# The bias of a routed layer from unsplit fp32 operands, in four 64x64 blocks of the TensorE array

**Trace summary.** One profiled execution on the slowest core, in us unless ns is written; L12 is line 12 of the kernel. 1 busy time (PEld: TensorE's weight loads), 2 busy tenths in 40 slices (PEclk: granted clock), 3 DMA queues, 4 the chain that ended last, 5 costly groups with the idle time before them and its releaser, 6 DMA issues.

```text
span 598.6 us, 11239 instructions
## 1 busy us (share of the span) xinstructions
PE 566.4 (95%) x3675; PEld 485.7 (81%) x3675; DVE 474.9 (79%) x942; ACT 256.2 (43%) x601; POOL 211.6 (35%) x127
## 2 busy tenths in 40 slices
PE   0688999999999999999999999999999999999995
PEld 0567888889888888888888888888888988888884
DVE  7867877888779887798778887798868987776775
ACT  4157433664265623654345632655226533332110
POOL 3300234443342445333343443413453332323424
PEclk9999999999999999999999999999999999999998
DMA  6268899999998999999989999989999999999743
GB/s 225 70 209 287 274 350 359 342 360 342 326 327 304 331 358 359 316 338 325 342 308 342 363 358 330 322 306 336 333 358 317 326 329 353 347 342 345 260 180 141
DMA packets 69784, 186.14 MB, mean 311 GB/s; under 512 B 8708, under 2 KB 40708, under 8 KB 57604
## 3 DMA queue, kind: packets, MB, share of 16 engines
q1 hardware_dynamic: 69764, 185.89, 89.4%
HBM read 151.14 MB, written 34.73 MB: 311 GB/s over the span
## 4 chain that ended last, share of the span: by engine, by line
PE 86%; DVE 7%; DMA 4%; issue 2%; ACT 1%; SPq 0%; DVEq 0%
PE y L1166 33%; PE y L1177 26%; PE bank_t L1219 9%; PE bias_p L1262 5%; PE bias_p L1264 5%; PE bank_s L1119 2%; DVE ph_int L685 2%; DMA us<-in_x_rev 2%; PE bank_s L1249 2%; PE bank_t L1238 2%; DMA toe<-filters 1%; PE bank_t L1228 1%; DVE zs L670 1%; DMA filters<-k_parts 1%; DVE zs L869 1%
## 5 line engine op out<-in xcount | busy, mean ns | idle before, releaser
L401 POOL TENSOR_TENSOR zs<-zs,xs 128x1024 f32<-128x1024 f32 x62 | 148.3, 2392 | 269.0 <-DVE zs L933 205.6
L1166 PE MATMUL y<-u_hi,toe 128*128 128x512 f32 x744 | 200.4, 345 | 0.0
L1166 PEld LDWEIGHTS y<-u_hi,toe 128*128 128x128 f32 x744 | 130.9, 189 | 10.0
L1166 PE MATMUL y<-u_lo,toe 128*128 128x384 f32 (+1 forms) x372 | 128.2, 353 | 0.0
L1177 PE MATMUL y<-u_hi,toe_g 128*128 128x512 f32 x480 | 119.0, 321 | 0.0
L1177 PEld LDWEIGHTS y<-u_hi,toe_g 128*128 128x128 f32 x480 | 85.6, 189 | 4.9
L878 DVE TENSOR_TENSOR zs<-y,mask 128x512 f32<-128x512 f32 x68 | 46.7, 687 | 41.7 <-PE y L1166 41.7
L933 DVE TENSOR_TENSOR zs<-zs,bias_p 128x1024 f32<-128x1024 f32 x62 | 75.3, 1214 | 5.1 <-PE bias_p L1264 5.1
L848 DVE TENSOR_TENSOR u_lo<-us,u_hi 128x2048 fp32r<-128x2048 f32 x32 | 77.3, 2416 | 0.9 <-ACT u_hi L497 0.9
L1177 PE MATMUL y<-u_lo,toe_g 128*128 128x512 f32 x240 | 77.1, 321 | 0.0
L497 ACT ACTIVATE u_hi<-us 128x2048 fp32r<-128x2048 f32 x32 | 61.4, 1917 | 34.9 <-PE y L1177 32.5
(11 more groups left out here) (159 smaller groups left out, 785.2 us busy)
## 6 DMA issues: line engine op xcount, KB each, us to landing
us<-in_x_rev SPq DMA_DIRECT2D x32, 1024.0 KB, 9.1
toe_g<-filters SPq DMA_DIRECT2D x32, 1024.0 KB, 11.4
xs<-in_x SPq DMA_DIRECT2D x32, 1024.0 KB, 11.1
toe<-filters SPq DMA_DIRECT2D x31, 1024.0 KB, 7.1
out_dram<-zs SPq DMA_DIRECT2D x31, 1024.0 KB, 5.8
toe_f<-filters SPq DMA_DIRECT2D x60, 256.0 KB, 9.1
filters<-k_parts SPq DMA_DIRECT2D x32, 34.0 KB
out_dram<-zs SPq DMA_DIRECT2D x2, 512.0 KB, 2.7
```

The lines of the kernel that those rows point to most:

```text
L401: nc.gpsimd.tensor_tensor(zs[k % 4][:, cs, :, :], zs[k % 4][:, cs, :, :], xs[k % 2][:, cs, :, :], ALU.add).then_inc(final, 1)
L1166: ins = nc.tensor.matmul(y[j][:, lo:hi, :], tiles[k % 2][:, part, d * P:(d + 1) * P], u[:, lo - d:hi - d, j, :], start=(n == 0), stop=(n = ...
```

**Old kernel.**

| | before |
|---|---|
| device time, median of 3 | 600.61 us (600.34 to 601.12) |
| the profiled execution | 600.7 us, its span 598.6 us |
| TensorE (PE) busy | 566.4 us, 95% |
| VectorE (DVE) busy | 474.9 us, 79% |
| ScalarE (ACT) busy | 256.2 us, 43% |
| GpSimd (POOL) busy | 211.6 us, 35% |
| DMA engines' share | 89.4%, 311 GB/s |
| granted TensorE clock, mean | 0.997 |
| chain of waits | PE 86%, DVE 7%, DMA 4%, issue 2% |

**Task.**

```python
# x (128, 64, 1024): batch B, channels H, length L; E = 64 experts, TOP = 8
y = irfft(rfft(x, 2L) * rfft(K, 2L))[..., :L] + x * D      # a long convolution, one filter K per channel
y = y * (arange(L) < length[:, None])[:, None, :]
flat = y.reshape(-1, 1024)                                  # a token is one (batch, channel) pair
scores = softmax(flat @ router_weight.T + router_bias)
topk_w, topk_idx = top_k(scores, 8)
w_dense = scatter(topk_w)                                   # (T, 64), eight weights a row
out = x + flat * topk_w.sum(-1) + w_dense @ expert_bias     # the last term is "the bias" here
```

**Modification.** The bias and the weight sum are computed from unsplit fp32 weights and table. A bias chunk is two matmuls of 64 rows x 64 columns (side 0 and 1 of the output's partitions); even chunks take the upper 64 partitions of table and weights, odd chunks the lower 64, so four blocks of the array are addressed. The weight sum is two matmuls of 128 x 64 with a table of 0.5 (the weights stand twice). The subtractions for the low parts of weights and table are gone. On TensorE, a group's filter rows and weight transposes move from behind the odd part of the convolution's second channel to directly ahead of the bias' second half. The last group's bias is one call per channel.

```diff
-        weight_t = sb("weight_t", [P, 2 * B], F32R)
+        weight_t = sb("weight_t", [P, 2 * B])
+            nc.gpsimd.memset(halves[:, :], 0.5)
...
-                if there(g - 1):
-                    low_weights(g - 1)
...
             def weight_sums(g):
+                bias_free(g, 0)
...
-                nc.tensor.matmul(wsum_p, ones[:, :], weight_t[:, :], start=True, stop=True)\
-                  .then_inc(wsum_mm, 1)
+                for side in range(2):
+                    ins = nc.tensor.matmul(wsum_p[side * E:(side + 1) * E, :], halves[:, 0:E], weight_t[:, :],
+                                           start=True, stop=True)
+                ins.then_inc(wsum_mm, 1)
...
                 for q in range(2):
                     for odd in range(2):
-                        cols = bass.ts(4 * half + 2 * q + odd, P)
-                        nc.tensor.matmul(bias_p[:, odd, q, :], ebt_hi[:, cols], weight_t[:, :],
-                                         start=True, stop=False)
-                        ins = nc.tensor.matmul(bias_p[:, odd, q, :], ebt_lo[:, cols], weight_t[:, :],
-                                               start=False, stop=True)
+                        rows = slice(odd * E, (odd + 1) * E)
+                        for side in range(2):
+                            at = (4 * half + 2 * q + odd) * P + side * E
+                            ins = nc.tensor.matmul(bias_p[side * E:(side + 1) * E, odd, q, :], ebt[rows, at:at + E],
+                                                   weight_t[rows, :], start=True, stop=True)
                 ins.then_inc(bias_mm, 1)
...
+                if there(g - 2):
+                    bias_free(g - 2, 1)
+                if there(g + 2):
+                    filters_of(g + 2, it, k + 2)
+                if there(g - 1):
+                    weights(g - 1)
                 if there(g - 2):
                     bias(g - 2, 1)
                 if paired(g):
                     odds(g, it, k, 1)
                 else:
                     convolve(g, it, k, 1, 0)
-                if there(g + 2):
-                    filters_of(g + 2, it, k + 2)
-                if there(g - 1):
-                    weights(g - 1)
...
-            def last_bias(j, half):
+            def last_bias(j):
...
+                for n in range(HALF):
+                    for bank in range(2):
+                        rows = slice(bank * E, (bank + 1) * E)
+                        for side in range(2):
+                            at = (HALF * bank + n) * P + side * E
+                            ins = nc.tensor.matmul(y[j][side * E:(side + 1) * E, HALF * bank + n, :],
+                                                   ebt[rows, at:at + E], weight_last[rows, cols], start=(j == 0),
+                                                   stop=True, skip_group_check=(j == 1))
```

More of the change, by code:

```diff
@@ L109, in build @@
         ebt = sb("ebt", [P, L])
-        ebt_hi = sb("ebt_hi", [P, L], F32R)
-        ebt_lo = sb("ebt_lo", [P, L], F32R)
         ident = sb("ident", [P, P])
         ones = sb("ones", [P, P], F32R)
+        halves = sb("halves", [P, E])
         logit_t = sb("logit_t", [P, 2 * B])
@@ L123, in build @@
         weight2 = sb("weight2", [P, 2, 2, E])
-        weight_t = sb("weight_t", [P, 2 * B], F32R)
-        weight_last = sb("weight_last", [P, 2 * B], F32R)
+        weight_t = sb("weight_t", [P, 2 * B])
+        weight_last = sb("weight_last", [P, 2 * B])
         md = sb("md", [P, 5, H])
@@ L225, in build @@
         weight_mm = sem("weight_mm")
-        weight_hi_ready = sem("weight_hi_ready")
         weight_t_ready = sem("weight_t_ready")
-        expert_hi_ready = sem("expert_hi_ready")
-        expert_lo_ready = sem("expert_lo_ready")
         wsum_mm = sem("wsum_mm")
@@ L579, in _ @@
             act.wait_ge(consts_loaded, 112)
-            nc.scalar.activation(ebt_hi[:, :], ebt[:, :], ACT.Copy).then_inc(expert_hi_ready, 1)
             round_filter(1)
@@ L619, in group @@
                         act.wait_ge(bias_mm, 2 * (g - 1))
-                    nc.scalar.activation(weight_t[:, :], weight_p, ACT.Copy).then_inc(weight_hi_ready, 1)
+                    nc.scalar.activation(weight_t[:, :], weight_p, ACT.Copy).then_inc(weight_t_ready, 1)
             run(act, group, G)
@@ L639, in last_weights @@
                 nc.scalar.activation(weight_last[:, j * B:(j + 1) * B], last_weight_p[j], ACT.Copy)\
-                  .then_inc(weight_hi_ready, 1)
+                  .then_inc(weight_t_ready, 1)
             act.wait_ge(weight_mm, G - 1)
             act.wait_ge(bias_mm, 2 * (G - 2))
-            nc.scalar.activation(weight_t[:, :], weight_p, ACT.Copy).then_inc(weight_hi_ready, 1)
+            nc.scalar.activation(weight_t[:, :], weight_p, ACT.Copy).then_inc(weight_t_ready, 1)
             last_logits(0)
@@ L912, in weigh @@
                                                ALU.is_equal, ALU.mult).then_inc(kept_step, 1)
[L914 to L918, removed]
             def scale(g, k, half):
@@ L970, in last_weigh @@
                   .then_inc(weights_ready, 1)
[L972 to L977, removed]
             def last_scale(j, c0, c1):
@@ L1018, in group @@
                     split(g + 1, k + 1)
[L1019 to L1022, removed]
                 if there(g - 1):
@@ L1075, in _ @@
             weigh(G - 2)
-            low_weights(G - 2)
             masked(*last, 0, 1)
@@ L1086, in _ @@
             masked(*last, 1, 1)
-            last_low_weights(0)
             last_scale(0, HALF, NC)
@@ L1094, in _ @@
             last_mix(0, HALF, NC, 1, 1)
-            last_low_weights(1)
             last_mix(0, 0, HALF, 2, 1)
@@ L1099, in _ @@
             last_scale(1, 0, HALF)
-            last_mix(1, 0, HALF, 4, 3)
+            last_mix(1, 0, HALF, 4, 2)
         @block.tensor
@@ L1240, in weights, with bias_free @@
                 ins.then_inc(weight_mm, 1)
+            def bias_free(g, half):
+                if not (isinstance(g, int) and g == 0 and half == 0):
+                    pe.wait_ge(mixed, 2 * g + half)
             def weight_sums(g):
+                bias_free(g, 0)
                 if not (isinstance(g, int) and g == 0):
@@ L1349, in last_weight_sum @@
                 pe.wait_ge(weight_t_ready, G + j)
-                nc.tensor.matmul(last_wsum_p[j], ones[:, :], weight_last[:, j * B:(j + 1) * B], start=True, stop=True)\
-                  .then_inc(wsum_mm, 1)
+                for side in range(2):
+                    ins = nc.tensor.matmul(last_wsum_p[j][side * E:(side + 1) * E, :], halves[:, 0:E],
+                                           weight_last[:, j * B:(j + 1) * B], start=True, stop=True)
+                ins.then_inc(wsum_mm, 1)
             def place_x():
@@ L1359, in place_x @@
                     ins = nc.tensor.matmul(y[1][:, cs, :], ident[:, :], xs[(G - 1) % 2][:, cs, 1, :], start=True,
-                                           stop=False)
+                                           stop=True)
                 ins.then_inc(x_placed, 1)
-            def last_bias(j, half):
+            def last_bias(j):
                 pe.wait_ge(weight_t_ready, G + j)
                 cols = slice(j * B, (j + 1) * B)
[L1367 to L1374, removed]
+                for n in range(HALF):
+                    for bank in range(2):
+                        rows = slice(bank * E, (bank + 1) * E)
+                        for side in range(2):
+                            at = (HALF * bank + n) * P + side * E
+                            ins = nc.tensor.matmul(y[j][side * E:(side + 1) * E, HALF * bank + n, :],
+                                                   ebt[rows, at:at + E], weight_last[rows, cols], start=(j == 0),
+                                                   stop=True, skip_group_check=(j == 1))
+                ins.then_inc(bias_mm, 1)
             last = (G - 1, G // UNROLL - 1, UNROLL - 1)
@@ L1380, in _ @@
             convolve(*last, 0, 0, begin=6)
+            bias_free(G - 3, 1)
             logits(G - 2, UNROLL - 2)
@@ L1391, in _ @@
             convolve(*last, 1, 1, end=3)
+            bias_free(G - 2, 1)
             last_tokens(0)
@@ L1398, in _ @@
             last_tokens(1)
-            last_bias(0, 0)
-            last_bias(0, 1)
+            last_bias(0)
             place_x()
@@ L1403, in _ @@
             last_weight_sum(1)
-            last_bias(1, 1)
-            last_bias(1, 0)
+            last_bias(1)
 def kernel(x, itok_B_78_3631, L0_cond_log_dt, L0_cond_C, L0_cond_log_A_real, L0_cond_A_imag, L0_cond_D,
```

**Forecast.** TensorE was taken to bound the steady part; -0.12 + 0.33 + 0.15, about +0.35 us a group times 31, is +11 us, the tail -3: 600.6 + 11 - 3 = 608.6, rounded to 608 us, range 594 to 622.

**Outcome.** The kernel now needs 6.1% more time.

| | before | after |
|---|---|---|
| device time, median | 600.68 us (600.34 to 601.12) | 637.35 us (637.07 to 637.62) |
| ratio | | 1.061 (95%: 1.0591 to 1.0628) |
| PE busy | 566.4 us, 95% | 588.8 us, 93% |
| DVE busy | 474.9 us, 79% | 460.3 us, 72% |
| chain of waits | PE 86%, DVE 7% | PE 70%, DVE 21% |

The kernel became 36.7 us slower. The forecast was slower too, by 7, with a range that ended at 622 us.

A forecast was written before the change was run, and what follows sets the result against it.

The forecast's parts named there:

- the bias' matmuls alone, two halves: Steady groups on TensorE: each bias half falls from 0.94 to 0.88 us, saving 0.06, or 0.12 us a group.
- TensorE sets the time, what VectorE loses buys nothing: Steady part, 200 to 500 us: TensorE busy 299.11 of 300.00 us, VectorE 246.23, so dropping the low-weights subtraction gains nothing.
- Four blocks run at once, as two do in the logits: Bias half of 16 unsplit fp32 records: at the logits' pace of about 0.22 us a pair, 4 x 0.22 = 0.88 us.
- the rival in which row blocks don't overlap: Bias halves: 0.8 us more in each of 62 halves, about 655 us; chance one in ten.
- One or two changes of block shape a group come in: TensorE's steady groups: changes between matmul shapes cost about 0.1 us each, entered in the sum as +0.15 us a group.
- The weight sum goes from 0.11 to 0.44: Weight sum in each group on TensorE: becomes about two pairs of fp32 records, +0.33 us a group.
- The tail gains 3 us: Kernel's end: sixteen split matmuls per channel become fewer array rounds and two VectorE subtractions leave the chain, about -3 us.
- The strongest way to the other side: Shape changes cost nothing, weight sum hides under the logits' last pair; bias saves 4 us, tail 3: 594 us.

**Why the prediction failed.**

Two steps failed. The prediction had no term for the new place of the filter rows, where TensorE waits for VectorE, and it took the changes of block shape at 0.15 us a group, where 0.61 was measured. These are the two parts of the 36.7 us, of about equal size, and each was measured by a run.

**The filter rows stand where they must wait: 17.1 us.** With nothing but the filter rows put back behind the odd part of the convolution, the changed kernel took 620.25 us in place of 637.35. Ahead of the bias' second half they wait for VectorE's second scaling, since they are written into the bank that the weight sum lies in. In two groups of four VectorE works on the next filters' tables before that scaling, and TensorE idles 1.23 us and 0.6 us. Six rounds of the loop at 1.3 + 0.7 us are 12 us, the first group of the loop adds 0.8 and the start of the kernel 2.0 (the first logits begin at 50.24 us, at 48.21 with the rows put back). Another 1.3 us come from one group in each round that takes 18.17 in place of 17.95. Together that is 16.1 us, of 16.5 by which the spans of the two profiled executions differ. The move of filter rows and transposes together, on the kernel before, cost 27.4 us. The two costs don't add: the order alone 27.4, the block form with the filter rows back 19.6, and both 36.7, not 47. A likely reason, not tested apart: in the changed kernel TensorE itself is slower and VectorE has lost a subtraction of 0.43 us a group, so less of the wait shows. The block form with both filter rows and transposes at their old place was not run.

**The block form costs TensorE 0.69 us a group: 19.6 us.** That is what is left with the filter rows put back. Its 28 groups of the loop take 17.95 us each, where a group of the kernel before took 17.26 and every fourth 0.3 more for a wait that is now gone: 17.5 us. The start adds 0.8, the last six bias halves with the work around them 2.5, and the tail gives 0.6 back. The 0.69 splits as follows, in the timeline of that run against a group of the kernel before with no wait:

| term, us a group | forecast | measured |
|---|---|---|
| the bias' matmuls alone, two halves | -0.12 | -0.15 (2 x 0.865 against 2 x 0.94) |
| weight sum with the logits before it | +0.33 | +0.21 (2.31 against 2.10) |
| changes of block shape around the bias | +0.15 | +0.61 |
| sum | +0.35 | +0.67 (0.69 from group to group) |

Point by point:

- *TensorE sets the time, what VectorE loses buys nothing.* Nearly right for VectorE's subtraction: in the kernel before the logits waited for VectorE's masking six times, 1.3 us in all, and with the filter rows put back that wait is gone. It was wrong as a ground to look at TensorE's pace only: VectorE at 82% was not the bound, but in some groups its order put work just ahead of what TensorE would now wait for.
- *Four blocks run at once, as two do in the logits, so a half of the bias is 0.88 us of matmuls.* Right. With the filter rows put back and each half computed twice, the kernel took 673.63 us in place of 620.25, and sixteen more records cost 0.865 us. So the rival in which row blocks don't overlap, a tenth of the chances, is out; by its own terms it would have been 658 us, not 655. The Trainium skill, "TensorEngine Tiling (Array Packing)", Key Properties, says that different tiles can load and multiply in parallel; this trace agrees, with four rounds for 16 records. The size of the gain, 0.15 us a group, is small because fp32 takes back what four blocks give: eight split whole-array matmuls had taken 0.94 us.
- *One or two changes of block shape a group come in, at 0.1 each.* This step failed by a factor of four, in the count more than in the price: four changes stand around the two halves, at 0.15 each. (The one between logits and weight sum went away; that gain is in the row of the weight sum.) Both halves now lie between neighbours of another shape: the half itself takes 0.16 us more than its records (1.025 against 0.865), the token transposes behind the first 0.06 more, the weight transposes ahead of the second 0.11 more, and the convolution behind it 0.12 more (2.07 against 1.95): 2 x 0.16 + 0.06 + 0.11 + 0.12 = 0.61. The 0.16 are paid once a half: thirty-two records in place of sixteen took 1.89 us in place of 1.025. The data type is not what costs ahead of the bias, where weight transposes and blocks are both fp32. For the 0.12 behind it, where fp32 turns back into fp32r, no run separates the two. That the neighbours' shapes cost was also shown by a swap in the changed kernel: with the transposes ahead of the filter rows, so that there are three changes of shape in place of four, the same instructions took 17.81 us, in a group with no wait, in place of 17.98. The same page of the Trainium skill, in the same section, says that a change of tiling mode drains TensorE; the traces show an added pause at each change, which agrees, and give 0.15 to 0.21 us for one: 0.61 over four around the bias, 0.17 by the swap, 0.21 between logits and weight sum.
- *The weight sum goes from 0.11 to 0.44.* The 0.11 was the distance from one weight load to the next; from matmul to matmul it was 0.23. The term was overestimated, +0.33 against +0.21. The new sum takes 0.53, and the logits ahead of it 0.10 less, since they have the same shape now. With the sum as one whole-array fp32r matmul again, and the filter rows put back, the kernel took 616.23 us, only 4.0 less: the shorter matmul saves 0.33 us a group, and the change of shape that comes back between logits and sum takes 0.21 of it.
- *The move of filter rows and transposes.* The prediction had no term for it, and so put it at nothing without a reason. The wait for the scaling stands in the function that makes the filter rows, and the timeline before already showed the second scaling ending 1.68 us after the start of the bias' half that they were to be put ahead of. This was the step that put the time outside the range: with the filter rows put back it was 620.25 us, within the forecast's 622.
- *The tail gains 3 us.* It gained 0.7: from the last logits to the end of the span 12.77 us before (598.6 - 585.83), 12.09 after (635.2 - 623.11). That is about what the first channel's bias lost on the chain of waits, 1.74 us before and 1.03 after. The last channel's bias shrank to 1.1 us, but VectorE's scalings and additions set the end: in the chain before, they alone fill it from 592.00 us on, and the subtraction ahead of them has 0.04 us.
- *The strongest way to the other side, 594 us*, needed changes of shape that cost nothing. They cost four times what the forecast had for them.

**What to carry to other kernels.**

An instruction that is moved takes its wait with it: look up what it waits for, and when that ends in the latest of the repeating groups, not in the first one that the timeline shows. Array blocks in fp32 do run side by side, but each change of block shape between neighbours cost TensorE 0.15 to 0.21 us here; keep matmuls of one shape together, and count the changes before the matmuls. Where two changes are made at once, time each alone: here the new order cost 27.4 us, the block form with the filter rows at their old place 19.6, and both 36.7.

**What the runs showed of the hardware.**

- Sixteen fp32 records of 64 x 64 with 256 columns take 0.865 us in four blocks of the array, 0.054 us each; in two column blocks of 128 x 64 the 16 records of the logits take 1.78 us with no change of shape behind them. Twice as many blocks, half the time.
- The price of a change of shape shows on both sides: in the later start of the first instruction of the new shape, and in the first pitches behind it. The logits' sixteen records measured 1.78 us ahead of a matmul of their own shape and 1.88 ahead of a whole-array one.
- A change from fp32r to fp32 of the same shape costs nothing that shows: in the kernel before, the token transposes (fp32) started 0.12 us after the last fp32r matmul of the bias, the same distance as between the bias' own matmuls. The way back is not settled. Behind those transposes the second 512-column matmul of the convolution started 0.32 us after the first, 0.23 is usual, with the whole array on both sides. Behind the 64x64 blocks it was 0.34. Whether the return to fp32r or the transposes' own length makes the 0.32 was not tested.
